# A state-space mixer followed by two feed-forward layers: projection weights placed in the weight ring, feed-forward operands built earlier, the last tile's chain interleaved with units

## What was changed

The split projection weights, the input rows and some small tiles move into the ring of feed-forward weights, and the raw projection weights, needed at the start alone, take the place of the split operands, so that these can be written while projections still run. The first ring weights are loaded later, when tile 7's rows are normalized (slot 0) or projected (the others). Pair 0 is transposed in tile 5, pairs 1 and 2 in tile 6, pair 3 in tile 7, alternately into the banks of the decays and of the projections; pair loads use two buffers in phase 0. What is left of tile 7 (its second chunk, three output projections) is placed between the products of units 0, 1 and 2, and these three units use the same set of four banks. GpSimd takes the weights of units 1 to 4 in between. The core of the diff:

```diff
@@ -110,7 +110,23 @@
 
 
 def set_of(ph, u):
-    return (FIRST_SET[ph] + u) % 2
+    return 0 if ph == 0 and u == 1 else (FIRST_SET[ph] + u) % 2
+
+
+def behind_unit(ph, u):
+
+    if ph == 0:
+        return (0, 1, 2, 0)[u] if u < 4 else u - 1
+    return 0 if u < 2 else U0[ph] + u - 1
+
+
+def xf_buf(ph, j, half):
+    return half if ph == 0 else 2 * (j % 2) + half
+
+
+def xf_loads(ph, j):
+
+    return j + 1 if ph == 0 else (PAIRS if j % 2 == 0 else 0) + 2 * (ph - 1) + j // 2 + 1
 
 
...
     dn_raw = [sb(f"dn{p}_raw", [DM], F32, ring_at + DN_BYTES * p + DN_BYTES // 2) for p in range(n_pos)]
-    raw_in = sb("raw_in", [KT, PROJ])
-    raw_out = sb("raw_out", [H, DM])
+    place[0] = ring_at
+    xin = [sb(f"xin{i}", [DM]) for i in range(CPT)]
+    ln1_row = sb("ln1_row", [DM])
+    squares = [sb(f"squares{i}", [DM]) for i in range(CPT)]
+    assert place[0] <= ring_at + SLOT_BYTES
+    place[0] = ring_at + SLOT_BYTES
+    win_hi = sb("win_hi", [KT, PROJ], F32R)
+    win_lo = sb("win_lo", [KT, PROJ], F32R)
+    dt_feat = sb("dt_feat", [T1])
     assert place[0] <= ring_at + SLOTS * SLOT_BYTES
...
     hf_lo = sb("hf_lo", [BLOCKS, 2, HALF], F32R)
     hf_end = place[0]
     place[0] = hf_at
-    win_hi = sb("win_hi", [KT, PROJ], F32R)
-    win_lo = sb("win_lo", [KT, PROJ], F32R)
-    xin = [sb(f"xin{i}", [DM]) for i in range(CPT)]
+    raw_in = sb("raw_in", [KT, PROJ])
+    raw_out = sb("raw_out", [H, DM])
+    assert place[0] <= hf_end
+    place[0] = hf_end
+
+    hT_at = place[0]
     hT_hi = sb("hT_hi", [KT, T1], F32R)
     hT_lo = sb("hT_lo", [KT, T1], F32R)
-    dt_feat = sb("dt_feat", [T1])
-    ln1_row = sb("ln1_row", [DM])
-    assert place[0] <= hf_end, (place[0], hf_end)
-    place[0] = hf_end
+    xf_late = [sb(f"xf{i + 2}", [DM], F32, hT_at + 4 * DM * i) for i in range(2)]
 
...
@@ -382,6 +400,13 @@
 
             return s * SUPER + half * HALF + c * P
 
+        def pair_banks(ph, j):
+
+            if ph == 0:
+                return (bank[B_D], bank[B_E]) if j % 2 == 0 else (bank[0], bank[1])
+            b = UNIT_BANKS[LAST_SET[ph - 1]]
+            return bank[b[2 * (j % 2)]], bank[b[2 * (j % 2) + 1]]
+
...
-                load_weights(g)
             for c in range(CPT):
                 mixer_slot(Tile(0), c, first=True)
             with sp.Fori(0, (NT1 - 4) // 2) as j:
                 for t in range(2):
                     for c in range(CPT):
                         mixer_slot(Tile(1 + t, j, 2), c)
+            load_pair(0, 0)
             for c in range(CPT):
                 mixer_slot(Tile(NT1 - 3), c)
+            load_pair(0, 1)
+            sp.wait_ge(win_full, USES * (NT1 - 1) + CPT)
+            load_weights(0)
+            mixer_slot(Tile(NT1 - 2), 0, ahead=False)
+            load_pair(0, 2)
+            mixer_slot(Tile(NT1 - 2), 1, ahead=False)
+            sp.wait_ge(win_full, USES * NT1)
+            load_weights(1)
+            load_pair(0, 3)
+            load_weights(2)
+            mixer_slot(Tile(NT1 - 1), 0, ahead=False)
             load_weights(3)
-            mixer_slot(Tile(NT1 - 2), 0, ahead=False)
-            load_pair(0, 0)
-            load_pair(0, 1)
-            mixer_slot(Tile(NT1 - 2), 1, ahead=False)
-            mixer_slot(Tile(NT1 - 1), 0, ahead=False)
-            load_pair(0, 2)
             mixer_slot(Tile(NT1 - 1), 1, ahead=False)
-            load_pair(0, 3)
-            store_h1(Tile(NT1 - 1), 0)
 
             def after_mixer():
 
-                sp.wait_ge(xbc_ready, CONV_G * NT1)
-                sp.wait_ge(halo_ready, NT1)
                 sp.wait_ge(yz_ready, NCH)
                 sp.wait_ge(y_full, NCH)
                 sp.wait_ge(y_summed, NCH)
                 sp.wait_ge(cdec_ready, NCH)
                 sp.wait_ge(out_full, NCH)
+                sp.wait_ge(h1_squared, NCH + 1)
 
             def store_act(g):
...
-                    chunk_outputs(i, c, b, last and c == CPT - 1)
+                    if i.first == NT1 - 3 and i.j is None and c == 1:
+                        transpose_pair(0, 0)
+                    chunk_outputs(i, c, b, False)
                     if c == CPT - 1 and ahead:
                         transpose_norm(i.next(2))
-                    if last:
-                        transpose_pair(0, 2 * c + 1)
+
+            def sixth_tile(i, b):
+                chunk_scores(i, 0, b, 0)
+                project(i.next(), 0, i.of(CPT, 1))
+                out_project(*before(i, 0), i.of(CPT, 1))
+                chunk_outputs(i, 0, b, False)
+                transpose_pair(0, 1)
+                chunk_scores(i, 1, b)
+                pair_taken(1)
+                project(i.next(), 1, i.of(CPT, 1))
+                transpose_pair(0, 2)
+                out_project(*before(i, 1), i.of(CPT, 2))
+                chunk_outputs(i, 1, b, False)
+
+            def last_tile(i, b):
+
+                pair_taken(2)
+                decays(i, 0)
+                turn_tokens(i, 0, b)
+                products_of_tokens(i, 0, b)
+                transpose_pair(0, 3)
+                decays(i, 1)
+                chunk_outputs(i, 0, b, False)
+
+            def between_products(ph, u, k):
+
+                i, b = Tile(NT1 - 1), (NT1 - 1) % 2
+                if ph:
+                    return
+                if u == 0 and k == 0:
+                    out_project(*before(i, 0), i.of(CPT, 1))
+                if u == 0 and k == 3:
+                    turn_tokens(i, 1, b)
+                    products_of_tokens(i, 1, b)
+                if u == 1 and k == 1:
+                    out_project(i, 0, i.of(CPT, 2))
+                if u == 1 and k == 3:
+                    chunk_outputs(i, 1, b, True)
+                if u == 2 and k == 3:
+                    pe.wait_ge(h1_ready, NCH - 1)
+                    out_project(i, 1)
 
             def transpose_pair(ph, j):
 
                 q = PAIRS * ph + j
-                banks = [0, 1] if ph == 0 else UNIT_BANKS[LAST_SET[ph - 1]][2 * (j % 2):2 * (j % 2) + 2]
+                banks = pair_banks(ph, j)
                 for half in range(2):
                     if normed(ph):
                         pe.wait_ge(xf_ready, 2 * q + half + 1)
                     else:
-                        pe.wait_ge(xf_in[2 * (j % 2) + half], 16 * (q // 2 + 1))
-                    if ph == 0 and j == 0:
-                        pe.wait_ge(win_evac, USES * NT1)
-                        pe.wait_ge(hT_lo_ready, CPT * NT1)
-                    elif ph == 0 or j >= 2:
-                        behind = q if ph == 0 else q - 1
+                        pe.wait_ge(xf_in[xf_buf(ph, j, half)], 16 * xf_loads(ph, j))
+                    if ph == 0 and j % 2 == 0:
+                        pe.wait_ge(exp_done, 2 * CPT * (NT1 - 2 + j // 2))
+                    elif ph == 0:
+                        pe.wait_ge(win_evac, USES * (NT1 - 1) + CPT + PART0 if j == 1 else USES * NT1)
+                    elif j >= 2:
                         if half == 0:
-                            pe.wait_ge(hf0_hi, behind)
-                            pe.wait_ge(hf0_lo, behind)
-                            pe.wait_ge(t_sum, 3 * behind)
+                            pe.wait_ge(hf0_hi, q - 1)
+                            pe.wait_ge(hf0_lo, q - 1)
+                            pe.wait_ge(t_sum, 3 * (q - 1))
                         else:
-                            pe.wait_ge(x32_copied, behind)
+                            pe.wait_ge(x32_copied, q - 1)
                     elif half == 0:
                         done = U0[ph]
...
+                    pe.wait_ge(u2_ready, behind)
                 product(b2, slot, 4, 4, True).then_inc(p6_full, 1)
-                if u >= 2:
-                    pe.wait_ge(prod0_ready, g - 1)
+                between_products(ph, u, 1)
+                if u == 0 and ph == 0:
+                    pe.wait_ge(exp_done, 2 * NCH)
+                if u == 3 and ph == 0:
+                    pe.wait_ge(xb_copied, NCH)
+                if behind:
+                    pe.wait_ge(prod0_ready, behind)
                 product(b3, slot, 5, 5, True).then_inc(p7_full, 1)
-                if u == 1 and ph == 0:
+                between_products(ph, u, 2)
+                if u == 3 and ph == 0:
                     pe.wait_ge(h1_ready, NCH)
-                if u >= 2:
-                    pe.wait_ge(prod1_ready, g - 1)
+                if behind:
+                    pe.wait_ge(prod1_ready, behind)
                 product(b4, slot, 3, 3, True).then_inc(p5_full, 1)
+                between_products(ph, u, 3)
                 pe.wait_ge(p1_copied, g + 1)
                 product(b1, slot, 1, 1, False).then_inc(gate0_full, 1)
-                if u == 0 and ph == 0:
-                    pe.wait_ge(h1_ready, NCH - 1)
-                    out_project(Tile(NT1 - 1), CPT - 1)
                 pe.wait_ge(u3_ready, g + 1)
                 product(b3, slot, 2, 6, False).then_inc(up0_full, 1)
...
+                if here == NT1 - 2:
```

(227 more changed lines are left out.)

166 lines of the change are left out of this document (86 added, 80 removed).

## The computation

```python
def layer(x):                                    # x: [2048, 512]
    h = rmsnorm(x, ln1_w)
    z, xs, B, C, dt = split(h @ w_in.T)          # 512, 128, 128, 512, 4
    xBC = silu(causal_conv4(concat(xs, B, C)) + conv_b)
    dt = softplus(dt + dt_bias)
    # per chunk of 128 tokens and head of 4, with a carried state [128, 128]:
    #   Y = (C B^T * decay) (dt X) + C state * exp(cs) + D * X
    h1 = x + (Y * silu(z)) @ w_out.T
    h2 = rmsnorm(h1, ln2_w)
    mlp = (silu(h2 @ gate_w.T) * (h2 @ up_w.T)) @ down_w.T      # 1792 wide
    x2 = layernorm(x + h1 + mlp)
    ffn = (silu(x2 @ W_gate.T) * (x2 @ W_up.T)) @ W_down.T      # 1376 wide
    return layernorm(x2 + ffn)
```

## The kernel as it stood

| | |
|---|---|
| median of 3 runs | 1127.0 us (1125.57 to 1128.95) |
| the profiled execution's own time | 1127.03 us |
| its span | 1125.0 us |
| TensorE matmul busy | 1039.1 us (92%) |
| VectorE busy | 744.2 us (66%) |
| ScalarE busy | 482.7 us (43%) |
| GpSimd busy | 653.6 us (58%) |
| mean granted TensorE clock | 0.978 |

### One profiled run, no edit

One profiled execution on the slowest core, in us unless ns is written; L12 is line 12 of the kernel. 1 busy time (PEld: TensorE's weight loads), 2 busy tenths in 40 slices (PEclk: granted clock), 3 DMA queues, 4 the chain that ended last, 5 costly groups with the idle time before them and its releaser, 6 DMA issues. The chain is left out here.

```text
span 1125.0 us, 15499 instructions
## 1 busy us (share of the span) xinstructions
PE 1039.1 (92%) x5074; PEld 856.2 (76%) x5074; DVE 744.2 (66%) x1401; ACT 482.7 (43%) x849; POOL 653.6 (58%) x617
## 2 busy tenths in 40 slices
PE   4899999988549999999999999999999999999995
PEld 4777877867338888878878887887888878888884
DVE  5888988888654555586366655774566685666645
ACT  4577676675523333443233334622333542333420
POOL 6443543645733777654777766648776636876500
PEclk9899999999869999999999999999999999999998
DMA  5211111121202333673523338544334734333723
GB/s 188 95 38 38 40 56 47 47 78 36 75 10 85 112 112 112 216 243 113 196 77 111 113 122 296 210 140 150 112 113 163 278 120 160 113 113 127 266 94 121
DMA packets 68038, 138.83 MB, mean 123 GB/s; under 512 B 7680, under 2 KB 14080, under 8 KB 67840
## 3 DMA queue, kind: packets, MB, share of 16 engines
q1 hardware_dynamic: 67968, 137.95, 35.7%
HBM read 99.12 MB, written 38.80 MB: 123 GB/s over the span
## 5 line engine op out<-in xcount | busy, mean ns | idle before, releaser
L1651 POOL TENSOR_TENSOR slot_lo<-slot_raw,slot_hi 128x448 fp32r<-128x448 f32 x200 | 229.8, 1185 | 131.0 <-ACT slot_hi L992 131.0
L746 PE MATMUL bank<-hf_hi,slot_hi 128*128 128x512 f32 x700 | 273.9, 391 | 13.5 <-DVE hf_lo L1390 10.2
L746 PE MATMUL bank<-hf_lo,slot_hi 128*128 128x512 f32 x700 | 273.0, 390 | 0.0
L746 PE MATMUL bank<-hf_hi,slot_lo 128*128 128x512 f32 x700 | 272.9, 390 | 0.0
L746 PEld LDWEIGHTS bank<-hf_hi,slot_hi 128*128 128x128 f32 x700 | 131.7, 188 | 43.1 <-issue 10.4
L809 PE MATMUL bank<-dn_hi,a_hi 128*128 128x512 f32 x400 | 158.3, 396 | 4.1 <-DVE a_lo L1397 4.1
L1397 DVE TENSOR_TENSOR a_lo<-araw,a_hi 128x512 fp32r<-128x512 f32 x100 | 105.8, 1067 | 80.0 <-ACT a_hi L1044 79.9
L811 PE MATMUL bank<-dn_hi,a_lo 128*128 128x512 f32 x400 | 156.3, 391 | 0.0
L810 PE MATMUL bank<-dn_lo,a_hi 128*128 128x512 f32 x400 | 156.2, 391 | 0.0
L746 PEld LDWEIGHTS bank<-hf_hi,slot_lo 128*128 128x128 f32 x700 | 131.8, 188 | 27.6
L746 PEld LDWEIGHTS bank<-hf_lo,slot_hi 128*128 128x128 f32 x700 | 131.8, 188 | 27.0
(11 more groups left out here) (160 smaller groups left out, 1915.3 us busy)
## 6 DMA issues: line engine op xcount, KB each, us to landing
act_scratch<-prod SPq DMA_DIRECT2D x50, 512.0 KB, 2.9
araw<-act_scratch SPq DMA_DIRECT2D x100, 256.0 KB, 3.0
slot_raw<-in_w_gu SPq DMA_DIRECT2D x50, 384.0 KB, 3.8
dn_raw<-in_w_dn SPq DMA_DIRECT2D x50, 256.0 KB, 4.8
a<-in_w_gu SPq DMA_DIRECT2D x50, 128.0 KB, 3.0
xin<-in_x SPq DMA_DIRECT2D x16, 256.0 KB, 2.9
xres<-in_x SPq DMA_DIRECT2D x16, 256.0 KB, 2.6
h_scratch<-h1b SPq DMA_DIRECT2D x16, 256.0 KB, 2.4
```

The costliest lines, as they stand in the source:

```text
L746: mm = nc.tensor.matmul(psum[:], w[slot][:, wb, k, :], h[:, xb, k, :], start=start and k == 0 and i == 0, stop=k == 1 and i == 2, skip_gro ...
L1651: G.tensor_tensor(lo[:, part], w[:, part], hi[:, part].bitcast(F32), ALU.subtract).then_inc(wt_lo, 1)
```

## Forecast, written ahead of the run

TensorE was taken to set the pace except around the last mixer tile, where 36 us were lost; 5 + 9 + 6 + 4 = 24 us stay, so a 12 us gain gives 1115 us, range 1106 to 1124 us.

## Measured

Faster: a run takes 1.2% less time than it did.

The changed kernel took 1113.68 us (median of 4 runs, 1113.26 to 1114.49) against 1126.28 us before on the same chip: ratio 0.9879, 95% interval 0.9864 to 0.9894, so 12.6 us or 1.2% faster. Timed again on the chip of the last two experiments it took 1113.63 us, ratio 0.9871 (0.9852 to 0.9891). The profiled execution took 1113.76 us with a span of 1112.0 us.

The account below looks back on a forecast made before the run.

Parts of the forecast that it names:

- the stretch that it reasoned about: Around the last mixer tile, 280 to 340 us: TensorE busy for only 32.17 of 60 us, partly at low clock.
- 36 us were said to be at stake: Around the last mixer tile: 27.8 us of idle TensorE plus 7.8 us lost to low clock, 36 us in all.
- 5 us were charged for tiles 5 and 6: Tiles 5 and 6: building pairs there adds VectorE work beside projections, making these tiles 5 us longer.
- 9 us idle before unit 0: Between last projection and unit 0: pairs 2 and 3 still queue on VectorE, leaving TensorE idle about 9 us.
- 6 us were charged inside units 0 to 2: Units 0 to 2: waits of 6 us, from GpSimd's lows behind gates and from one shared set of banks.
- 4 us were charged for low clock around the gap: Around the gap before unit 0: some 4 us go to TensorE's low clock.
- Nothing was given for moving the projection weights: Steady tiles: moving the projection weights adds no instruction there, so it was given no gain.
- The rival: VectorE lengthens tiles 5 and 6 by 19 us, units 0 to 3 lose 5 us each: 1130 us; slower 0.05.

Follow-up runs that it names:

- the last two experiments: The kernel before with only the new memory placement, 1122.49 us, and the changed kernel timed again with nothing edited, 1113.63 us.

## Afterwards

### Why the prediction was right, and which terms were off

The forecast was 1115 us; measured were 1113.7. The main cause is the one it named: before, 57.4 us passed from the last activation of z to unit 0, in which TensorE was idle for 28.6 us and ran at a granted clock of 0.76; after, it is 25.4 us with 8.2 us idle at 0.80. Of those 32 us, 6.1 come back in longer tiles 5 and 6 and 10.3 in units 0 to 13, which take in products that had run ahead of them. 32.0 - 6.1 - 10.3 = 15.6 us, by which unit 13 is ahead. Behind it the changed kernel's profiled execution took 2.8 us longer than the one before (652.8 against 650.0 us; a second execution of the changed kernel took 651.0), so the spans differ by 13.0 us and the medians by 12.6.

That the time came within 1.3 us of the forecast is in part luck. The forecast gain was 12 us; the stretch that it reasoned about gained 15.6, and 2.8 us for which it had no term went the other way. It also gave nothing to the new placement of the weights, which alone was worth 6.1 us when timed (1122.5 against 1128.5 us, ratio 0.9946, interval 0.9926 to 0.9965), so that what it did count gave 6.5 to 8.8 us of the timed gain (12.6 on one chip, 14.9 on the other).

Three parts were separated. Up to unit 13 one profiled execution of each took 263.3 us before, 260.7 us with the new placement alone, 255.0 with the pairs built early but the last tile's chain ahead of unit 0, 255.3 with the chain interleaved but the pairs late, and 247.6 with all. Timed, the four ratios to the kernel before are 0.9946, 0.9908, 0.9929 and 0.9871 (0.9879 on the first chip), each with an interval of about 0.002 to either side. On top of the placement, early building gives 5.7 us by the traces and 4.3 by the medians, interleaving 5.4 and 2.5, both together 13.1 and 8.8. Both readings have the same order and agree that neither part alone reaches the time of the whole; they do not agree on sizes, and the timed effect of interleaving without early building is within the noise (the intervals of 0.9946 and 0.9929 overlap).

Point by point:

- **36 us were said to be at stake.** Idle and low-clock time around the last tile was 27.8 + 7.8 us in the trace of before. This holds as the measure: what is left, by a similar reading, is 6.1 + 8.2 + 2.9 + 3.4 = 20.6 us where the forecast left 24, and 36 - 20.6 = 15.4 is close to the 15.6 us measured up to unit 13.
- **5 us were charged for tiles 5 and 6, made longer by the pairs' VectorE work.** Measured 6.1 (4.9 on the other chip, 70.6 against 65.7). The size was right by a cancellation: the placement alone had made these tiles 1.9 us shorter (63.8 us), so pairs in them cost 8.0 us (6.8 on the other chip). The mechanism is only partly borne out. Over the kernel before, TensorE's busy time in the tiles rose by 4.4 us (58.1 to 62.5; 2.35 us of it are the transposes of two pairs, which had run behind these tiles, and the granted clock fell from 1.00 to 0.98) and its idle time by 1.7. The waits put down to VectorE are 4.1 us in these tiles (residual 1.2, low part 1.1, input rows 0.9, rows of a pair 0.9) and none with the placement alone. No run shows that these are the cost: with the normalizations cut to 8 columns the tiles became 1.0 to 2.2 us shorter, but by TensorE's busy time at a higher granted clock and not by its idle time, and that cut took only 1.2 us from VectorE for three pairs.
- **9 us idle before unit 0 were charged to VectorE's queue.** Measured 25.4 - 17.16 = 8.2 us. VectorE is named for 3.6 us (rows of a pair) and 0.6 us. The other 4.1 us are a wait for the low part of the last chunk's decay inputs, which stood in GpSimd's queue behind the gate of the chunk before it; the gate itself waited 2.5 us for a VectorE sum made behind pair 3's normalization. So VectorE's queue is in both halves, but in one of them through an order of GpSimd's queue that the prediction did not count. No run moved that instruction ahead of the gate.
- **6 us were charged inside units 0 to 2, for GpSimd's low parts behind the gates and for the shared banks.** Only 2.9 us. It was the wait that was named, for the low weights of unit 2 behind the gate of the last chunk: with the gate moved behind the lows, units 0 to 13 took 147.3 instead of 150.5 us and the kernel 1110.99 us, ratio 0.9843. The second half of this term, three units on one set of banks, cost nothing: TensorE then has no wait between 310 and 365 us. This was the most mis-sized of the terms that were not zero.
- **4 us were charged for low clock around the gap.** 17.16 us at 0.80 are 3.4 us.
- **Nothing was given for moving the projection weights.** This step failed. It counted instructions in the steady tiles, and the gain lies in tiles 5 and 6: with the weights loaded late, ScalarE's 1.68 us for unit 0's high part no longer stand ahead of the decay inputs that TensorE waits for (these waits fell from 5.7 to 3.4 us), and GpSimd's 4.45 us of low parts have left tile 5 too. With the placement alone the kernel took 1122.5 us against 1128.5, ratio 0.9946; the trace shows 2.6 us of it.
- **The rival was that VectorE makes the tiles longer by 19 us and that each of four units loses 5 us.** Tiles grew by 6.1 us and one unit of four waited, for 2.9 us. VectorE was busy for 62.87 of 71.8 us in the two tiles, against 54.99 of 65.7 before: it still had idle time.

### What to carry to other kernels

A serial tail between two stages is shortened from both ends: preparing the next stage's operands earlier, and putting what is left of the old stage between the next one's first products. Neither alone reached the time of both: the stretch took 255.0 and 255.3 us with one of them and 247.6 with both, and the kernel 1118.1 and 1119.8 us against 1113.7. A single run with everything changed would not have shown that about half a percent (ratio 0.9946) came with the placement, which keeps the splitting of weights out of a bad moment: when an operation moves, look at what stood behind it in its engine's queue. In an interleaved stretch, order each helper engine's queue so that nothing the next product needs stands behind an operation that waits for the old chain. One swap of two lines took away a wait of 2.9 us; the 4.1 us wait for the last decay inputs has the same pattern and was left in.

### What the runs showed of the hardware that was not expected

A short VectorE instruction on two tensors in SBUF can last as long as the GpSimd instruction beside it. The two normalizations of a pair, cut to 8 of 512 columns, took 0.35 us at one place and 2.25 us at another. The timeline of VectorE in the run with the short normalization:

```profile
266.88 0.35 DVE L1504 SCALAR_TENSOR_TENSOR xf<-xf,h_rstd,ln_row 128x8 f32<-128x8 f32 x2
...
294.11 2.25 DVE L1504 SCALAR_TENSOR_TENSOR xf<-xf,h_rstd,ln_row 128x8 f32<-128x8 f32 x2
```

and of GpSimd at the second place (four instructions in a row, 1.16 us each):

```profile
291.72 4.62 POOL L1788 TENSOR_TENSOR slot_lo<-slot_raw,slot_hi 128x448 fp32r<-128x448 f32 x4 [1.85 <-ACT slot_hi L1111]
```

Where GpSimd was idle (from 266.7 us on) the pair took 0.35 us; beside the weight lows each took about one GpSimd instruction's length. The Trainium skill, in "SBUF — State Buffer", section "SBUF: two separate sides", says that a VectorE instruction with two SBUF inputs and a GpSimd instruction that reads SBUF take a shared port pair exclusively, each for the whole instruction, and that the other is blocked meanwhile. These rows agree. So do those of the changed kernel, where the normalizations have all 512 columns: two took 1.40 us at 266.37 us, with GpSimd idle, and 2.56 us at 284.97 us, where it was working. For an experiment it means that shortening such an instruction takes its cost away only where GpSimd is idle (1.40 to 0.35 us here); beside GpSimd's work, at 285 us, 1.59 of the 2.56 us stayed.
